# A two-layer retention decoder on eight cores: a new order at the attention and feed-forward borders, and the first weight chunk loaded in two transfers

## The chip, the cores and the metric

The kernel runs on the eight cores of one Trainium2 chip. Two cores work on each of the four batch elements: both run the two layers on all its 512 rows, and each keeps its own half of them for the last stages. The metric is the device time of the slowest core in microseconds (us). Each core has TensorE (PE, matmuls and transposes), VectorE (DVE), ScalarE (ACT), GpSimd (POOL) and SyncE (SP, which here issues nearly all DMA transfers). Each engine works through its own queue in order, and engines wait for each other by semaphores.

## The reference

```python
x = x + attn_stack(layernorm(x))          # two layers of the lines below
for i in range(2):
    xn  = layer_norm(x, ln_gamma, ln_beta)
    q, k, v = xn @ Wq[i], xn @ Wk[i], xn @ Wv[i]           # 8 heads of 64
    y   = group_norm((q @ k.T * D) @ v, gn_gamma, gn_beta) # D: causal decay
    ret = silu(xn @ Wg[i]) * y @ Wo[i] + x
    rn  = layer_norm(ret, ln_gamma, ln_beta)
    x   = gelu(rn @ W1[i] + b1[i]) @ W2[i] + b2[i] + ret
x = x + quantised_expert(layernorm(x))    # int8 linear, silu, int8 linear
x = x + moe(layernorm(x))                 # shared MLP and routed MLP
```

x is 4 x 512 x 512. All arrays are float32.

## The kernel before, in words

Products are made in float32 precision from two parts: each operand is split into a high part (rounded to the type fp32r) and a low part (the rest), and `split_product` (lines 202 to 204) adds high x high, high x low and low x high. So every weight chunk that is loaded has to be split: `raw_in` into `w_in` and `raw_out` into `w_out`, with ACT, DVE and POOL sharing the work (high parts by ACT and POOL, low parts by DVE and POOL).

A layer of attention runs over eight items. `ITEMS` (line 34) gives them as pairs (chunk of two heads, half of the 512 rows), in the order (0,0) (1,0) (0,1) (1,1) (2,0) (3,0) (2,1) (3,1). In the text n counts the items of both layers and i those of one layer, from 0 to 7. A weight chunk holds the columns of q, k, v and g, in this order, 512 columns each. On PE an item (`attn_item`, lines 465 ff.) is: `kv_rows` (keys and values, 24 products of 256 columns), q's products, `key_turn` (transposes of the keys), `values` of the item before, `sum_turn` (y without its mean) of the item before, `attn_out` of the item before that (output product), `scores`, `key_state` (for the first half of the rows), and g's products. `turn_back` transposes the normed y of an earlier item back. Which earlier item goes where at the edges, i = 0, 1, 6 and 7, is written out by hand, on every engine.

Around these, for item n: ACT copies keys (`k_rows`), q's high part, v's high part and the keys' high part, and scales and shifts the turned x (`ln_affine`, line 869). DVE applies v's decay (line 1261), makes the low parts (`low`, line 1092), masks the scores (line 1238), sums the state (`sum_state`, line 1248), norms y (`y_sum`, lines 1205 and 1207; `y_scale`, line 1213) and rows of x (lines 1136 and 1192), gates (`gate`, line 1219), and adds outputs to the residual (`add_out`, line 1231). POOL makes powers (`y_pow`, `norm_pow`, lines 1653 and 1658), low parts of v and of the keys, and the weights' first 1024 columns (`split_in`, lines 1669 and 1678 with `round_high` in 1649).

LayerNorm of a half of x is: statistics and rows on DVE with the power on POOL between them, transposes on PE (`ln_turn`, line 330), the affine step on ACT, and `ln_split` on DVE (a cast and a low part for each two of four column blocks, lines 1153 and 1092). PE waits for it in `x_ready`, two blocks at a time.

The feed-forward runs over the same eight items: four heads `ffn_head` (12 products each), GELU on ACT, rounding on POOL and low parts on DVE, and `ffn_out`. Its first two items take along what is left of attention: `sum_turn`, `attn_out` and `turn_back` of the last two items, and LayerNorm of the second half of x.

At the start SP issues, in this order: the first half of x in two transfers, weight chunk 0 (1 MB), the second half of x (0.5 MB), six small constants, chunk 1, the first output chunks and b2. PE runs warm-up products (line 798) until x is normed.

## Time and profile before

| | us |
|---|---|
| median of three runs | 525.06 |
| all runs | 525.06, 524.17, 575.23 |
| the profiled execution | 523.64 |
| its span on the slowest core, first to last instruction | 521.9 |
| spans of the eight cores | 520.5 to 521.9 |

| engine | busy share of the span |
|---|---|
| PE (products and transposes) | 95% |
| DVE | 68% |
| POOL | 47% |
| ACT | 40% |

The profile is one execution, read on the slowest core. Times in it count from the start of the span. A matmul's row shows its modelled end, so that back-to-back rows overlap. In square brackets a row names how long the engine was idle just before it and what released it. The granted clock is the share of TensorE's full clock of 2.4 GHz that the chip allowed in a stretch; its two levels are 1.00 (2.4 GHz) and 0.50 (1.2 GHz).

### The profile page before, as it was taken

What the parts mean: (1) busy time and instruction counts of PE and PEld (TensorE: products, weight loads), DVE (VectorE), ACT (ScalarE), POOL (GpSimd) and SP (SyncE); (2) the same over time, 40 slices, a digit from 0 to 9 for tenths busy, and PEclk for the clock granted to TensorE, in tenths of its full rate; (3) what the DMA queues carried; (4) which work ended last, traced back from release to release, by engine and by line L of the source; (5) the groups of instructions that cost most, each with busy time, mean ns of one, the idle gap of its engine ahead of it and who ended that gap; (6) DMA issues with size and microseconds to landing.
All of it is one profiled execution on the core that took longest, in us unless ns stands there. A gap on an engine that the chain in (4) does not pass through costs nothing.

```text
span 521.9 us, 8809 instructions; the slowest of 8 cores (520.5 to 521.9 us)
## 1 busy us (share of the span) xinstructions
PE 498.3 (95%) x3511; PEld 439.2 (84%) x3514; DVE 352.5 (68%) x579; ACT 207.2 (40%) x395; POOL 243.3 (47%) x178
## 2 busy tenths in 40 slices
PE   8799999999999999999999999999999888999997
PEld 3688998987999998989999888999986545999986
DVE  5667666767666264677666676577487995699883
ACT  3244555473433133445445645143431641342320
POOL 1522752683453365226725742652563701574751
PEclk9899999999999999999999999999999999999999
DMA  8603202524223002023007384204023000063521
GB/s 232 199 2 102 102 1 70 175 82 153 89 82 100 21 0 82 1 75 101 29 1 242 105 257 150 95 7 157 1 82 121 1 1 1 6 238 121 181 103 40
DMA packets 10344, 47.07 MB, mean 90 GB/s; under 512 B 1728, under 2 KB 2112, under 8 KB 5952
## 3 DMA queue, kind: packets, MB, share of 16 engines
q1 hardware_dynamic: 10016, 46.42, 27.3%
q8 instruction: 28, 0.46, 0.4%
q10 hardware_dynamic: 288, 0.09, 0.1%
q14 instruction: 12, 0.10, 0.1%
HBM read 45.99 MB, written 0.52 MB: 89 GB/s over the span
## 4 chain that ended last, share of the span: by engine, by line
PE 75%; DVE 10%; POOL 5%; issue 4%; ACT 3%; DMA 2%; SPq 0%; POOLq 0%; ACTq 0%; DVEq 0%
PE bank L202 22%; PE bank L204 21%; PE bank L203 21%; PE bank L439 2%; PE bank L396 2%; DMA raw_in<-wa_attn_dram 2%; DVE x_rows L1136 1%; PE bank L423 1%; POOL w_in L1669 1%; POOL y_rstd L1653 1%; POOL rstd L1658 1%; PE bank L383 1%; ACT w_out L859 1%; ACT x_affine L869 1%; DVE x_turned L1092 1%
## 5 line engine op out<-in xcount | busy, mean ns | idle before, releaser
L202 PE MATMUL bank<-x_turned,w_in 128*128 128x256 f32 x528 | 151.7, 287 | 2.3 <-DVE x_turned L1092 1.8
L203 PE MATMUL bank<-x_turned,w_in 128*128 128x256 f32 x528 | 149.4, 283 | 0.0
L204 PE MATMUL bank<-x_turned,w_in 128*128 128x256 f32 x528 | 149.4, 283 | 0.0
L202 PEld LDWEIGHTS bank<-x_turned,w_in 128*128 128x128 f32 x528 | 101.2, 192 | 5.8 <-issue 2.5
L1649 POOL TENSOR_TENSOR ffn_hidden<-hidden,one 128x512 fp32r<-128x512 f32 x41 | 51.4, 1257 | 111.7 <-ACT hidden L977 76.0
L203 PEld LDWEIGHTS bank<-x_turned,w_in 128*128 128x128 f32 x528 | 101.2, 192 | 0.7
L204 PEld LDWEIGHTS bank<-x_turned,w_in 128*128 128x128 f32 x528 | 101.2, 192 | 0.0
L1092 DVE TENSOR_TENSOR ffn_hidden<-hidden,ffn_hidden 128x512 fp32r<-128x512 f32 x41 | 53.8, 1322 | 48.0 <-POOL ffn_hidden L1649 48.0
L202 PE MATMUL bank<-w_out,ffn_hidden 128*128 128x512 f32 x164 | 64.8, 395 | 0.0
L203 PE MATMUL bank<-w_out,ffn_hidden 128*128 128x512 f32 x164 | 64.0, 390 | 0.0
L204 PE MATMUL bank<-w_out,ffn_hidden 128*128 128x512 f32 x164 | 63.9, 390 | 0.0
L1678 POOL TENSOR_TENSOR w_in<-raw_in,w_in 128x1024 fp32r<-128x1024 f32 x24 | 62.2, 2590 | 1.9
L977 ACT ACTIVATE hidden<-bank,params 128x256 f32<-128x256 f32 x64 | 30.2, 474 | 69.4 <-PE bank L204 69.3
L1649 POOL TENSOR_TENSOR w_in<-raw_in,one 128x1024 fp32r<-128x1024 f32 x24 | 46.3, 1930 | 14.3 <-DMA raw_in<-wa_attn_dram 8.9
L1092 DVE TENSOR_TENSOR w_in<-raw_in,w_in 128x1024 fp32r<-128x1024 f32 x24 | 43.8, 1827 | 4.6 <-ACT w_in L853 2.6
L202 PE MATMUL bank<-w_in,x_turned 128*128 128x256 f32 x128 | 38.1, 298 | 4.5 <-DVE x_turned L1092 4.4
L859 ACT ACTIVATE w_out<-raw_out 128x1024 fp32r<-128x1024 f32 (+2 forms) x25 | 30.0, 1199 | 26.5 <-PE bank L204 26.5
L1092 DVE TENSOR_TENSOR w_out<-raw_out,w_out 128x1024 fp32r<-128x1024 f32 (+2 forms) x27 | 36.9, 1366 | 1.5 <-ACT w_out L859 1.4
L204 PE MATMUL bank<-w_in,x_turned 128*128 128x256 f32 x128 | 36.8, 287 | 0.0
L203 PE MATMUL bank<-w_in,x_turned 128*128 128x256 f32 x128 | 36.7, 287 | 0.0
L204 PEld LDWEIGHTS bank<-w_out,ffn_hidden 128*128 128x128 f32 x164 | 30.8, 188 | 6.7
L202 PEld LDWEIGHTS bank<-w_out,ffn_hidden 128*128 128x128 f32 x164 | 30.9, 188 | 6.1 <-issue 0.4
(234 smaller groups left out, 910.4 us busy)
## 6 DMA issues: line engine op xcount, KB each, us to landing
raw_in<-wa_mlp_dram SPq DMA_DIRECT2D x9, 1024.0 KB, 7.3
raw_in<-wa_attn_dram SPq DMA_DIRECT2D x8, 1024.0 KB, 6.8
raw_in<-wa_ffn_dram SPq DMA_DIRECT2D x8, 1024.0 KB, 9.5
raw_out<-wb_ffn_dram SPq DMA_DIRECT2D x8, 1024.0 KB, 6.5
raw_out<-wb_mlp_dram SPq DMA_DIRECT2D x9, 512.0 KB, 4.9
raw_out<-wb_attn_dram SPq DMA_DIRECT2D x8, 256.0 KB, 3.3
quant_area_attn<-quant_w_dram SPq DMA_DIRECT2D x1, 1024.0 KB, 7.0
quant_area_attn<-x_rows_dram SPq DMA_DIRECT2D x1, 1024.0 KB, 13.2
```

The lines of the kernel that those rows point to most:

```text
L202: pe.matmul(out_, wh, vh, start=start, stop=False)
L203: pe.matmul(out_, wh, vl, start=False, stop=False)
L204: return pe.matmul(out_, wl, vh, start=False, stop=stop)
L383: mm = pe.matmul(bank[4][:, 0:4 * HEAD], kR[:, part, t, :], v, start=(t, part) == (0, 0), stop=(t, part) == (HT - 1, 1))
L396: mm = pe.matmul(bank[2 + r][:, j * HALF:HALF + j * P], kT[rows, n % 2, kp, keys], qT[rows, n % 2, qp, rest], start=(kp, qp) == (0, 0), st ...
L423: mm = pe.matmul(o[:, rest], vH[:, n % 2, t, r, :, :].rearrange("p s n -> p (s n)"), S_diag[:, r, 0, cols], start=t == 0 and h == 0, stop= ...
L439: mm = pe.matmul(bank[5][:, at_:at_ + HEAD], yT[:, r, t * P:(t + 1) * P], centre[:, :], start=True, stop=True)
L859: act.activation(WB[:, g % 2, 0, 0:n], rawB[:, g % 2, 0:n], ACT.Copy).then_inc(s["wb_hi"], 1)
L977: act.activation(hid[:, ft, :], bank[ft][:, 0:HALF], ACT.Gelu_apprx_tanh, bias=b1[:, l * CHUNKS + c, ft:ft + 1]).then_inc(s["f_gelu"], 1)
L1092: return dve.tensor_tensor(dst, full, f(hi), ALU.subtract)
L1649: return pool.tensor_tensor(hi, full, one[:, 0:1].to_broadcast([P, n]), ALU.mult)
L1678: pool.tensor_tensor(WA[:, g % 2, 1, 0:WSPLIT], rawA[:, g % 2, 0:WSPLIT], f(WA[:, g % 2, 0, 0:WSPLIT]), ALU.subtract).then_inc(s["wa_lo_fi ...
```

## The change

What it does, by place:

- Start. Chunk 0 comes in two transfers, k's and v's columns first (signal `raw_kv`), then q's and g's (`raw_in0`). The second half of x is loaded after the constants and chunk 1. Ten warm-ups instead of eighteen stand ahead of the first product. ACT makes the high part of k and v, then the affine step, then the high part of q and g; DVE makes the low part of k and v, `ln_split`, the low part of q and g, and then norms the residual. k's and v's products wait for their own columns only. ACT makes the high part of chunk 1's first columns, which POOL made before. Statistics of the second half of x move on DVE behind the keys' low part of item 0.
- Items 0 and 1 of layer 0. `key_state(0)`, `sum_state(0)`, and the state's high and low parts go from item 0 into item 1.
- Item 1 of both layers. `ln_split` of x's second half goes ahead of the norm of y on DVE, and ACT squares y before it splits `w_out`.
- Items 6 and 7. `values` of the item before goes ahead of q's products; `attn_out(12)` (n of layer 1; 4 of layer 0) is no longer cut in two in item 6; `turn_back` goes into g's products of item 6; `attn_out` goes between the two row tiles of `kv_rows` in item 7; `sum_turn` goes ahead of the scores in item 7; LayerNorm's rows go ahead of q's low part on DVE; splits of weights move on ACT, DVE and POOL.
- First feed-forward item. The order on PE is head 0, `sum_turn`, head 1, `turn_back` of item 6, heads 2 and 3, `turn_back` of item 7, `attn_out` of item 6. The sum of the last item goes to bank 4 instead of bank 5. ACT, DVE and POOL follow this order; ACT's split of `w_out` goes from behind GELU 2 to the end, and DVE gates item 7 ahead of its low parts.
- Turn into quantisation. The first transposes wait for two GELUs fewer.

The diff, cut to its core:

```diff
@@ sync @@
-            load_in(0)
-            sp.dma_start(X[:, HT:TT, :], x_rows[:, HT:TT, :]).then_inc(s["x_loaded2"], 16)
+            sp.dma_start(key_value_roles(rawA[:, 0, :]), key_value_roles(wa_attn[0])).then_inc(s["raw_kv"], 16)
+            sp.dma_start(query_gate_roles(rawA[:, 0, :]), query_gate_roles(wa_attn[0])).then_inc(s["raw_in0"], 16)
...
             load_in(1)
+            sp.dma_start(X[:, HT:TT, :], x_rows[:, HT:TT, :]).then_inc(s["x_loaded2"], 16)
@@ tensor: attn_item @@
-                if h == 0:
+                if n == 0:
+                    pe.wait_ge(s["wa_lo_first"], 1)
+                elif h == 0:
                     weights_in(g)
...
-                kv_rows(g, h, i in (0, 2), n - 2 if 2 <= i < NI - 1 else -1)
-                if i == NI - 1:
-                    attn_out(n - 2)
+                kv_rows(g, h, i in (0, 2), n - 2 if 2 <= i < NI - 1 else -1, n - 2 if i == NI - 1 else -1)
+                if i >= NI - 2:
+                    values(n - 1)
...
+                if n == 0:
+                    pe.wait_ge(s["wa_lo_rest"], 1)
+                if n == 1:
+                    key_state(0)
                 role(g, h, 0, "a_q")
-                amid = 1 <= i < NI - 1
-                if amid:
+                if 1 <= i < NI - 2:
                     values(n - 1)
...
-                if 2 <= i < NI - 1:
+                if 2 <= i < NI - 2:
                     attn_out(n - 2, (0,))
-                if 1 <= i < NI - 1:
+                if i >= 1:
                     sum_turn(n - 1)
                 if 2 <= i < NI - 1:
-                    attn_out(n - 2, (1,))
+                    attn_out(n - 2, (1,) if i < NI - 2 else range(HT))
...
-                    role(g, h, 3, "a_g")
+                    gate_role(g, h, n - 1 if i == NI - 2 else -1)
@@ tensor: ffn_item, quant_turn, start @@
+                    if i == 0 and ft == 0:
+                        sum_turn(n)
                     if i == 0 and ft == 1:
-                        sum_turn(n)
-                    if i == 0 and ft == 2:
-                        attn_out(n - 1)
+                        turn_back(n - 1)
                     if i == 0 and ft == 3:
                         turn_back(n)
+                        attn_out(n - 1)
...
-                pe.wait_ge(s["f_gelu"], FT * LAYERS * NI)
+                pe.wait_ge(s["f_gelu"], FT * LAYERS * NI - (0 if h else 2))
...
-            warm_up(bank[0], 18)
+            warm_up(bank[0], 10)
@@ scalar @@
+                act.wait_ge(s["raw_kv"], 16)
+                act.activation(key_value_roles(WA[:, 0, 0, :]), key_value_roles(rawA[:, 0, :]), ACT.Copy).then_inc(s["wa_hi_first"], 1)
+                act.wait_ge(s["consts_loaded"], 16 * CONSTS)
+                ln_affine(0, 0, ATTN_LN_BANKS)
                 act.wait_ge(s["raw_in0"], 16)
-                act.activation(WA[:, 0, 0, 0:WSPLIT], rawA[:, 0, 0:WSPLIT], ACT.Copy).then_inc(s["wa_hi_first"], 1)
-                act.activation(WA[:, 0, 0, WSPLIT:2048], rawA[:, 0, WSPLIT:2048], ACT.Copy).then_inc(s["wa_hi_rest"], 1)
+                act.activation(query_gate_roles(WA[:, 0, 0, :]), query_gate_roles(rawA[:, 0, :]), ACT.Copy).then_inc(s["wa_hi_rest"], 1)
...
+                if n == 0:
+                    act.wait_ge(s["raw_in1"], 16)
+                    act.activation(WA[:, 1, 0, 0:WSPLIT], rawA[:, 1, 0:WSPLIT], ACT.Copy).then_inc(s["wa_hi_first"], 1)
...
+                if i >= NI - 2:
+                    y_copy(n - 1)
+                if i == NI - 2:
+                    split_out(chunk_of(2 * l, SPLIT_OUT_ATTN[i]))
...
                     if i == 0 and ft == 2:
-                        split_out(chunk_of(2 * l + 1, SPLIT_OUT_FFN[i]))
+                        y_affine(n)
                     if i == 0 and ft == 3:
-                        y_affine(n)
                         gated_hi(n)
+                        split_out(chunk_of(2 * l + 1, SPLIT_OUT_FFN[i]))
@@ vector @@
+                if i == NI - 1:
+                    add_out(n - 2, "a_out", "a_added")
+                    dve.wait_ge(s["a_added"], HT * pairs_before(n - 1))
+                    ln_stats(2 * l + 1, 0)
                 dve.wait_ge(s["k_copied"], n + 1)
...
+                if n == 1:
+                    sum_state(0)
...
+                if n == 1:
+                    state_low(0)
+                if n == 0:
+                    dve.wait_ge(s["x_loaded2"], 16)
+                    input_stats(HT, resid(1), range(HT))
...
+                if i == 1:
+                    ln_split(2 * l, 1)
+                if i >= 1:
+                    y_sum(n - 1)
...
-                if i == 1:
-                    ln_split(2 * l, 1, (0,))
-                    y_scale(n - 1)
-                    ln_split(2 * l, 1, (2,))
...
                 if i == 0:
+                    y_sum(n)
                     gate(n - 1)
                     gated_low(n - 1)
-                    y_sum(n)
+                    y_scale(n)
                     split_in(chunk_of(2 * l + 1, SPLIT_IN_AT[i]))
-                    y_scale(n)
+                    gate(n)
+                    gated_low(n)
...
                     if i == 0 and j == 0:
-                        gate(n)
                         split_out_half(chunk_of(2 * l + 1, SPLIT_OUT_FFN[i]), 0)
-                        gated_low(n)
                         split_out_half(chunk_of(2 * l + 1, SPLIT_OUT_FFN[i]), 1)
@@ gpsimd @@
                 if i >= 1:
                     y_pow(n - 1)
+                if i == NI - 2:
+                    split_in_high(chunk_of(2 * l, SPLIT_IN_AT[i + 1]))
...
-                if i in SPLIT_IN_AT:
+                if i == 0:
+                    split_in_high(chunk_of(2 * l + 1, SPLIT_IN_AT[i]))
+                    y_pow((l + 1) * NI - 1)
+                    split_in_low(chunk_of(2 * l + 1, SPLIT_IN_AT[i]))
+                elif i in SPLIT_IN_AT:
                     split_in(chunk_of(2 * l + 1, SPLIT_IN_AT[i]))
-                if i == 0:
-                    y_pow((l + 1) * NI - 1)
```

## Rows read from the trace of the kernel before

**Rows 1.** The page, part 1: busy us of each engine, share of span, instructions.

```profile
PE 498.3 (95%) x3511; PEld 439.2 (84%) x3514; DVE 352.5 (68%) x579; ACT 207.2 (40%) x395; POOL 243.3 (47%) x178
```

**Rows 2.** Waits of PE, whole run: us in total, times, longest.

```profile
PE bank L202 <- DVE x_turned L1092: 6.2, 9, 1.8
...
PE bank L624 <- ACT hidden L977: 0.6, 1, 0.6
```

**Rows 3.** Waits of PE at the border of layer 0, 100 to 131 us.

```profile
PE bank L202 <- DVE x_turned L1092: 0.9, 2, 0.5
PE bank L330 <- DVE x_rows L1136: 0.7, 1, 0.7
PE bank L202 <- DVE y_gated_parts L1092: 0.5, 1, 0.5
```

**Rows 4.** Timeline 0 to 16: start, us, engine, line, out<-in, count [idle before <-releaser].

```profile
1.65 0.42 SPq L273 DMA_DIRECT2D raw_in<-wa_attn_dram  x1
...
9.14 4.05 PE L798 MATMUL bank<-warm 128*128 128x512 bf16 x18
10.34 1.06 ACT L846 ACTIVATE w_in<-raw_in 128x1024 fp32r<-128x1024 f32 x1 [7.19 <-DMA raw_in<-wa_attn_dram]
...
11.43 2.36 DVE L1092 TENSOR_TENSOR w_in<-raw_in,w_in 128x1024 fp32r<-128x1024 f32 x2 [1.93 <-ACT w_in L846]
...
15.00 0.36 PE L202 MATMUL bank<-w_in,x_turned 128*128 128x256 f32 x1 [1.81 <-DVE x_turned L1092]
```

**Rows 5.** Windows: stretch, length; busy us of each engine; granted clock; DMA.

```profile
22.25:32.12 9.87, 8.54 (x73) 8.08 (x72) 7.87 (x19) 3.64 (x9) 4.22 (x4) 1.00 0.03 9
16.73:20.12 3.39, 3.39 (x19) 3.39 (x17) 0.63 (x3) 0.39 (x1) 3.28 (x2) 0.50 1.05 253
```

**Rows 6.** Timeline 15 to 41, the first two items and the third's beginning.

```profile
15.84 1.28 DVE L1166 BATCH_NORM_STATS2 stats<-resid 128x6 f32<-128x512 f32 x2
...
16.76 1.89 POOL L1649 TENSOR_TENSOR w_in<-raw_in,one 128x1024 fp32r<-128x1024 f32 x1 [8.94 <-DMA raw_in<-wa_attn_dram]
...
27.07 0.59 DVE L1248 TENSOR_REDUCE state_sum<-bank 64x64 f32<-64x128 f32 x2 [1.06 <-PE bank L383]
...
29.05 1.01 DVE L1092 TENSOR_TENSOR attn_work<-state_sum,attn_work 128x128 fp32r<-128x128 f32 x1 [0.33 <-ACT attn_work L955]
...
31.20 0.28 PE L423 MATMUL bank<-attn_work 128*128 128x256 f32 x1
...
33.95 1.93 ACT L869 ACTIVATE x_affine<-bank,params 128x256 f32<-128x256 f32 x4
...
36.71 0.42 DVE L1205 TENSOR_REDUCE y_square_sums<-y_squares 128x4 f32<-128x256 f32 x1 [2.19 <-ACT y_squares L895]
...
38.56 0.42 DVE L1213 TENSOR_TENSOR y_rows<-bank,y_rstd 128x256 f32<-128x256 f32 x1 [0.17 <-POOL y_rstd L1653]
...
40.99 0.38 PE L446 MATMUL bank<-ident,y_rows 128*128 128x128 f32 x2
```

**Rows 7.** Timeline of PE in layer 1, beginning of item 2.

```profile
225.88 0.36 PE L202 MATMUL bank<-w_in,x_turned 128*128 128x256 f32 x1 [0.70 <-DVE x_turned L1092]
```

**Rows 8.** Timeline 102 to 129, the border of layer 0.

```profile
102.31 1.00 DVE L1136 TENSOR_SCALAR x_rows<-resid,mean_var,rstd 128x512 f32<-128x512 f32 x2 [0.81 <-POOL rstd L1658]
...
115.77 1.92 ACT L859 ACTIVATE w_out<-raw_out 128x2048 fp32r<-128x2048 f32 x1 [0.87 <-PE bank L204]
...
118.84 1.40 DVE L1092 TENSOR_TENSOR w_out<-raw_out,w_out 128x1024 fp32r<-128x1024 f32 x1
...
122.23 1.27 DVE L1231 TENSOR_TENSOR resid<-resid,bank 128x512 f32<-128x512 f32 x2
...
126.06 2.22 POOL L1649 TENSOR_TENSOR ffn_hidden<-hidden,one 128x512 fp32r<-128x512 f32 x2
126.12 2.44 DVE L1136 TENSOR_SCALAR x_rows<-resid,mean_var,rstd 128x512 f32<-128x512 f32 x2 [0.81 <-POOL rstd L1658]
...
128.70 1.07 PE L330 MATMUL bank<-ident,x_rows 128*128 128x128 f32 x8 [0.74 <-DVE x_rows L1136]
```

161 lines of the change are left out of this document (92 added, 69 removed).

## Prediction

> **What bounds the kernel now.** The page first: TensorE (PE) is busy for 95% of the span [rows 1], so a change of order can win only where PE waits or where its clock is low. The view of PE's waits over the whole run shows how little that is: the two largest entries that this change aims at are 6.2 us in nine waits for the normalised x (x_turned), and 0.6 us ahead of the quantisation's transposes [rows 2]. The same view cut to one attention/feed-forward border shows three groups of waits there, 2.1 us in all [rows 3]. Last the timeline of the start: PE's first product stands at 15.00 [rows 4], and for 3.39 us right behind it the granted clock is 0.50, its lower level of 1.2 GHz [rows 5]. So there are four places: the start, the second half of x in each layer (items 1 to 2), the border of each layer, and the turn into quantisation.
>
> **Start, first product.** Chunk 0 is issued at 1.65 and ACT, waiting for its landing, starts at 10.34: 8.7 us for 1 MB [rows 4]. k's and v's columns are the first 0.5 MB of it, at the same place in SP's queue. Below, they land after half that time, at 6.0; above, with the whole, at 10.3. I take the middle, 8.2. ACT's high part (1.06) then ends at 9.3; PE's transposes are done by 9.14, where the warm-ups start, so the affine step can follow at once. DVE's low part is half of 2.36, to 10.45. Half the affine step (1.93 for four, [rows 6]) is done by 10.3. From the end of DVE's low parts (11.43 + 2.36 = 13.79) to the first product took 1.21; so it now stands at 10.45 + 1.21 = 11.7, which is 3.3 earlier. Landing at 10.3 would make it 13.8; landing early makes it 11.5 at best, since the transposes set the affine step. Ten warm-ups of 4.05/18 us end at 11.4 and leave PE 0.3 us idle, where 1.81 lay before.
>
> **Start, clock.** The lower clock followed that 1.81 us wait. 3.39 us at half speed cost 1.7; I take 1.6 back (0 if the clock falls all the same). The second half of x is ready 1.2 after the first and holds PE for about 0.3. So k, v and q end 3.3 + 1.6 - 0.2 = 4.7 earlier. q's and g's columns cost nothing: landing at 10.3 like the whole chunk now, their high part on ACT (behind the affine step) and low part on DVE (behind ln_split) end near 14, and q comes at 15.
>
> **Start, DVE's queue.** From q's low part (22.25) to v's decay of item 1 (32.12) DVE was busy 7.87 of 9.87 us [rows 5]. From this list sum_state (0.59) and state_low (1.01) leave, and the statistics of x's second half enter (1.28, and about 0.25 for the aggregates) [rows 6]: 7.8 busy. Of the 2.0 idle about half lay ahead of sum_state; I keep 1.0. The list starts at 22.25 - 4.7 = 17.55, plus 0.2 because ACT now first copies chunk 1 (1.06) before q's high part; so v's decay starts at 17.75 + 8.8 = 26.5. Now sum_state stands behind it, and values(0) on PE needs it: 26.5 + 0.42 (an estimate from the short operations of this size) + 0.59 + 0.15 = 27.65, against 31.20. PE, 4.7 ahead, waits there for some 1.5 us: a wait for DVE that was not there. What ACT's copy waits for, chunk 1, was there by 16.76 with x's second half in front of it [rows 6]; without these 0.5 MB it should land about 2 earlier, before ACT asks at 15.7.
>
> **x's second half.** Before, the affine step started 2.75 after values(0) (31.20 to 33.95); the key transposes between them waited for v's decay, which is now done by then, so I take 0.45 less, an estimate: 2.3, and 29.95. It ends at 31.9. The two DVE pairs no longer have the norm of y between them: they end at 32.1 and 33.2, while PE, still on scores and the gate, asks for them near 33 and 33.7. y's sum, power and scale took 38.56 + 0.42 - 36.71 = 2.27 [rows 6]; behind the pairs they end at 35.45, and turn_back(0) follows at 35.6 against 40.99. Since PE is ready for it near 34.5, a wait of 1 us is left, but the place is 5.4 earlier. From then on order and work are those of before up to item 6. So the start gives **5.4** (3 with the landings at their upper bounds, 7 with no wait on DVE).
>
> **The second layer** has the same step and the same wait (0.70 at 225.88, [rows 7]). From affine step to turn_back(0) was 7.04 (33.95 to 40.99), and is now 35.6 - 29.95 = 5.65: **1.35** (0 to 1.4).
>
> **Border, once per layer.** Items 6 and 7 on PE hold the same work in another order. Three of the moves cost: turn_back(5) inside the gate of item 6 comes before y_scale is done (about 0.5); values(6) no longer stands between q and scores(7), so the way q_hi, k_hi, k_low is open (an estimate from three such short steps: 0.35); attn_out(5) inside kv just meets gated_low(5). The split of w_out's chunk 3 moves ahead of q_low (0.7 on DVE, under values and q). On POOL, split_in_high waits for the gate of item 6 with diag_low(6) behind it, which values(6) needs 3 us later: free. SP's loads behind these splits go out earlier, into queues with nothing due. LayerNorm's rows now come well ahead of their transposes, but the affine step stands behind both diag_hi, so the feed-forward starts within 0.3 of before. There attn_out(6) goes behind the fourth head. ACT's w_out split needs it out, and now stands behind the fourth head, turn_back(7), y_affine and gated_hi: it started at 115.77 and starts near 117.2 (twelve products, a transpose and the hops later, less 0.2). Its 1.92 and DVE's two halves are unchanged; from the first half (118.84) to add_out (122.23) took 3.39 with one gated_low between, which has gone ahead: 3.0. So add_out comes at 117.2 + 1.92 + 3.0 = 122.1 against 122.23, and from there to PE's LayerNorm transposes at 128.70 nothing changes: 6.5 us of add, statistics, power and rows [rows 8]. PE arrives there earlier by all the waits it was spared and stands for some 2 us in one piece. The waits move; I count **0.2** per layer, 0.4 (bounds: all 2.1 gained, or 0.5 lost).
>
> In that chain the rows step takes 2.44, beside POOL's rounding of the hidden values (2.22), and 1.00 where POOL is not at work [rows 8]. The Trainium skill (GPSIMD Engine Reference, section 1, Specifications) has the reason: GpSimd shares its SBUF interfaces with VectorE. By it POOL, which still holds both roundings back until it has done LayerNorm's power, slows the rows again; were they apart, 1.4 per layer would be won on top.
>
> **Quantisation.** quant_turn(0) waits for two of the last four GELUs fewer: the 0.6 [rows 2] goes, and the last feed-forward product still has 5 us of other products ahead of it. **0.6** (0 to 0.6).
>
> **Sum.** 5.4 + 1.35 + 0.4 + 0.6 = 7.75. The profiled execution took 523.64 (span 521.9 and 1.7 around it): 515.9. The runs shown have their lowest at 524.17 and their median at 525.06, 0.5 to 1.4 above it; I add 0.6: **516.5**.
>
> **Rivals.**
> A, the forecast: 516.5, by itself 514.5 to 518.5. Chance 0.62.
> B, the border wins too: DVE and ACT finish ahead of PE at the LayerNorm transposes, so the 2.1 us of waits go in both layers: 516.5 - 2 x 1.9 = 512.7. For it: DVE idles in much of the border. Against: the last chain of [rows 8] has no slack and starts no earlier. 0.14.
> C, the clock: the new waits on PE (2 us at each border) are as long as the 1.81 after which the clock fell to 0.50 [rows 4, 5]. Once per layer that costs another 1.6: 519.7. Against: from 22.25 to 32.12 PE stood for 1.3 us in several waits, and the clock stayed at 1.00 [rows 5]. 0.13. The Trainium skill (TensorE: Matmul & The Clock Gate, part 1) speaks for it: the low clock is the default and only activity lifts it; it also speaks against ten warm-ups in place of eighteen.
> D, the split transfer does nothing: both halves share the queue's engines and k and v land with the rest at 10.3; first product 13.8, start 3.2 instead of 5.4: 518.7. 0.08.
> E, slower: x's second half, now issued behind chunk 1, lands late. DVE asks for it after k_low, near 18.3, and all of DVE's in-order queue stands behind it (chunk 1's low part, both masks). Each us past 18.3 costs one; it decides at 18.3 + 7.75, about 26, from which the kernel is slower than before, and by 2% at 36.5. Against: chunk 1 was there by 16.76 behind it; the two only swap. 0.03, of which 0.02 over 2%.
>
> **Range and chances.** 512.0 to 520.5: it takes in B's time, D's and C's, and leaves out the better half of B and what C or D give together. 2% (about what a measurement of this kernel can tell from no change) is 10.5 us from the median. Faster by more (under 514.6): B and a little of A, 0.16. Slower by more: 0.02. Within: 0.82.
>
> **What would show it.** The first product near 11.7 with the clock at full behind it; a PE wait of 1.5 at values(0) for DVE's sum_state, and one at turn_back(0) near 35.6; no wait for x_turned in items 2 of either layer; one long wait, near 2 us, at the LayerNorm transposes (line 330) of each border in place of four; no wait at quant_turn(0). The forecast is wrong if k and v land after 9, if line 330 waits under 1 us, or if a granted clock of 0.5 shows up behind any of the new waits.

## The result, and the profile after

The changed kernel took 522.18 us (median of 9 runs, 520.01 to 549.4), the kernel before, beside it, 524.78 us. The ratio is 0.994 with a 95% interval of 0.9926 to 0.9954: faster by 0.6%, well within 2%. In some executions the four cores of one die run at a lower granted clock and the whole takes some per cent longer; ratios and counts below leave these out, and without them the two medians are 521.57 and 524.69, which is 3.1 us. The forecast was 516.5 us with a range of 512.0 to 520.5: the sign was right, the gain of 7.75 us was not, and the time lies outside the range. The profiled execution of the changed kernel took 520.16 us against 523.64 before; so 3.5 us is what the two traces have to explain.

The page's part 1 of the changed kernel, and its view of PE's waits (us in total, times, longest), which answer to [rows 1] and [rows 2]:

```profile
PE 496.1 (96%) x3506; PEld 438.1 (85%) x3506; DVE 356.5 (69%) x579; ACT 209.0 (40%) x396; POOL 241.9 (47%) x177
```

```profile
PE bank L343 <- DVE x_rows L1178: 3.1, 2, 1.5
PE bank L210 <- DVE x_turned L1135: 2.1, 3, 1.3
PE bank L447 <- DVE attn_work L1135: 1.9, 2, 0.9
PE bank L447 <- DVE state_sum L1294: 1.6, 1, 1.6
```

The wait for the normalised x fell from 6.2 us in nine pieces to 2.1 in three, and the waits for y_gated and for the last GELUs are gone, as the change means. But three entries take their place: 3.1 us for LayerNorm's rows (the transposes, now line 343; 1.5 before), 1.6 for the state's sum, and 1.9 for attn_work at line 447, which is values(7) of each layer. The first two were forecast, the third was not.

Where the time went is read best from landmarks on PE: turn_back(0) and turn_back(8) (line 446 before, 472 after), the LayerNorm transposes of each border (330, 343) and the first of the quantisation's transposes (624, 649). The timeline of PE has these rows; first those of the kernel before that [rows 6] and [rows 8] don't show, then those after:

```profile
226.67 0.38 PE L446 MATMUL bank<-ident,y_rows 128*128 128x128 f32 x2
314.46 1.06 PE L330 MATMUL bank<-ident,x_rows 128*128 128x128 f32 x8 [0.74 <-DVE x_rows L1136]
383.35 0.87 PE L624 MATMUL bank<-ident,quant_area_attn 128*128 128x128 f32 x6 [0.56 <-ACT hidden L977]
```

```profile
36.53 0.44 PE L472 MATMUL bank<-ident,y_rows 128*128 128x128 f32 x2
...
125.34 1.06 PE L343 MATMUL bank<-ident,x_rows 128*128 128x128 f32 x8 [1.52 <-DVE x_rows L1178]
...
221.69 0.44 PE L472 MATMUL bank<-ident,y_rows 128*128 128x128 f32 x2
...
311.73 1.06 PE L343 MATMUL bank<-ident,x_rows 128*128 128x128 f32 x8 [1.54 <-DVE x_rows L1178]
...
379.89 1.03 PE L649 MATMUL bank<-ident,quant_area_attn 128*128 128x128 f32 x8
```

The change of each distance between two landmarks is what the stretch gained or lost. From turn_back(0) to the first transposes, for example, it was 128.70 - 40.99 = 87.71 and is 125.34 - 36.53 = 88.81.

| stretch on PE | forecast | measured |
|---|---|---|
| start to turn_back(0) | -5.4 | -4.46 |
| to the transposes of border 0 | -0.2 | +1.10 |
| to turn_back(8) in layer 1 | -1.35 | -1.62 |
| to the transposes of border 1 | -0.2 | +2.25 |
| to the quantisation's transposes | -0.6 | -0.73 |
| to the end of the span (521.9, 518.4) | 0 | -0.04 |
| sum | -7.75 | -3.50 |

Layer 1 and the quantisation came within 0.3 us of the forecast. The start fell short by 0.9, and the two borders lost 3.35 us where 0.4 was to be won. Now the start, in the timeline of the slowest core (core 5 in this profile):

```profile
9.89 1.06 ACT L871 ACTIVATE w_in<-raw_in 128x1024 fp32r<-128x1024 f32 x1 [6.74 <-DMA raw_in<-wa_attn_dram]
...
13.42 0.36 PE L210 MATMUL bank<-w_in,x_turned 128*128 128x256 f32 x1 [1.26 <-DVE x_turned L1135]
...
17.18 1.05 ACT L940 ACTIVATE w_in<-raw_in 128x1024 fp32r<-128x1024 f32 x1
...
29.23 0.35 PE L447 MATMUL bank<-attn_work 128*128 128x256 f32 x1 [1.62 <-DVE state_sum L1294]
...
31.13 1.02 ACT L897 ACTIVATE x_affine<-bank,params 128x256 f32<-128x256 f32 x2
```

k's and v's columns were there at 9.89, hardly ahead of the whole chunk before (10.34, [rows 4]), and the first product stands at 13.42, not 11.7. The other cores tell another story: the same ACT row starts at 7.61 to 8.35 on six cores and at 9.25 on core 2, and the first product at 11.43 to 11.95 and 12.78. The slowest core is the one with the latest landing.

The border of layer 0, timeline 98 to 126 of the same core, for [rows 8]:

```profile
98.80 2.38 POOL L1720 TENSOR_TENSOR w_in<-raw_in,w_in 128x1024 fp32r<-128x1024 f32 x1
98.93 2.26 DVE L1253 SCALAR_TENSOR_TENSOR y_var_eps<-y_square_sums,decays 128x4 f32<-128x4 f32 x1
101.11 0.56 DVE L1284 TENSOR_TENSOR bank<-bank,causal 128x384 f32<-128x384 f32 x1
...
102.84 0.38 PE L447 MATMUL bank<-attn_work 128*128 128x256 f32 x1 [0.93 <-DVE attn_work L1135]
...
104.92 0.36 PE L210 MATMUL bank<-x_turned,w_in 128*128 128x256 f32 x1 [0.43 <-DVE x_turned L1135]
...
114.05 1.91 ACT L887 ACTIVATE w_out<-raw_out 128x2048 fp32r<-128x2048 f32 x1
...
118.87 1.28 DVE L1277 TENSOR_TENSOR resid<-resid,bank 128x512 f32<-128x512 f32 x2
...
122.70 2.22 POOL L1700 TENSOR_TENSOR ffn_hidden<-hidden,one 128x512 fp32r<-128x512 f32 x2
122.76 2.43 DVE L1178 TENSOR_SCALAR x_rows<-resid,mean_var,rstd 128x512 f32<-128x512 f32 x2 [0.81 <-POOL rstd L1709]
```

The second row is the find. The scalar_tensor_tensor on 128x4 numbers, the second half of y_sum(6), took 2.26 us; at 14 of its 16 places in this trace it takes 0.16, and the other long one stands at the same place in layer 1 (284.11). It ends at 101.19, POOL's subtraction of the weight chunk at 101.18. The change put y_sum(6) ahead of both masks of item 7, so the masks start at 101.11 and values(7) waits 0.93 us, which it did not before. The affine step stands behind the masks, and the first head (line 210), which waits 0.43 us for the split of x in both kernels, comes later with it.

One thing more is in the windows of the same core, around border 1 (columns as in [rows 5]):

```profile
286.00:290.00 4.00, 2.73 (x20) 2.07 (x18) 3.02 (x7) 3.12 (x8) 2.41 (x3) 1.00 0.00 0
290.00:294.00 4.00, 3.89 (x21) 3.92 (x21) 1.32 (x3) 2.20 (x3) 2.23 (x2) 0.57 0.55 180
294.00:298.00 4.00, 4.00 (x36) 4.00 (x36) 1.67 (x5) 2.39 (x5) 2.70 (x2) 1.00 0.96 268
```

PE was busy for 2.73 of 4 us from 286 to 290, with the two waits in it, and right behind them the granted clock fell to its lower level (0.50, which is 1.2 GHz, for most of the next 4 us, 0.57 in their mean). Below, a fall is such a stretch at 0.50. In this profile cores 1 and 3 have a fall at border 0, cores 2, 4, 5 and 7 at border 1; the distance from turn_back(5) or turn_back(13) to the transposes is 36.72 to 36.79 us without it and 37.94 to 38.08 with it. A fall costs 1.2 us. Before, that distance was 35.04 (93.66 to 128.70), with turn_back(5) 0.6 later in PE's order.

### The profile page after: what moved, and what is told of

Same layout as the page of the kernel before. It is cut to its first block, busy times and chain, and to the rows that moved or that the text cites. A ratio compares the mean times of both kernels' runs of the same rounds, so it can differ in the third digit from the quotient of the medians.

```text
span 518.4 us, 8793 instructions; the slowest of 8 cores (515.8 to 518.4 us)
## 1 busy us (share of the span) xinstructions
PE 496.1 (96%) x3506; PEld 438.1 (85%) x3506; DVE 356.5 (69%) x579; ACT 209.0 (40%) x396; POOL 241.9 (47%) x177
## 4 chain that ended last, share of the span: by engine, by line
PE 78%; DVE 10%; issue 5%; ACT 2%; POOL 2%; DMA 2%; SPq 0%; POOLq 0%; ACTq 0%; DVEq 0%
PE bank L210 22%; PE bank L212 22%; PE bank L211 21%; PE bank L463 3%; PE bank L420 2%; DMA raw_in<-wa_attn_dram 2%; PE bank L447 1%; DVE x_rows L1178 1%; PE bank L343 1%; PE bank L407 1%; DVE w_in L1135 1%; PE bank L472 1%; PE bank L391 1%; PE bank L450 1%; POOL ffn_hidden L1700 1%
## 5 line engine op out<-in xcount | busy, mean ns | idle before, releaser
L1135 DVE TENSOR_TENSOR ffn_hidden<-hidden,ffn_hidden 128x512 fp32r<-128x512 f32 x41 | 55.1, 1352 | 46.8 <-POOL ffn_hidden L1700 46.8
L1732 POOL TENSOR_TENSOR w_in<-raw_in,w_in 128x1024 fp32r<-128x1024 f32 x23 | 59.9, 2602 | 1.5
L1700 POOL TENSOR_TENSOR w_in<-raw_in,one 128x1024 fp32r<-128x1024 f32 x23 | 44.4, 1929 | 8.5 <-PE bank L212 4.8
L210 PE MATMUL bank<-w_in,x_turned 128*128 128x256 f32 x128 | 37.2, 291 | 1.5 <-DVE x_turned L1135 1.3
L211 PE MATMUL bank<-w_in,x_turned 128*128 128x256 f32 x128 | 36.1, 282 | 0.0
L212 PE MATMUL bank<-w_in,x_turned 128*128 128x256 f32 x128 | 36.1, 282 | 0.0
## 6 DMA issues: line engine op xcount, KB each, us to landing
raw_out<-wb_mlp_dram SPq DMA_DIRECT2D x9, 512.0 KB, 5.0
raw_in<-wa_attn_dram SPq DMA_DIRECT2D x2, 512.0 KB, 8.7
```

The costliest lines, as they stand in the source:

```text
L210: pe.matmul(out_, wh, vh, start=start, stop=False)
L211: pe.matmul(out_, wh, vl, start=False, stop=False)
L212: return pe.matmul(out_, wl, vh, start=False, stop=stop)
L1135: return dve.tensor_tensor(dst, full, f(hi), ALU.subtract)
L1700: return pool.tensor_tensor(hi, full, one[:, 0:1].to_broadcast([P, n]), ALU.mult)
L1732: pool.tensor_tensor(WA[:, g % 2, 1, 0:WSPLIT], rawA[:, g % 2, 0:WSPLIT], f(WA[:, g % 2, 0, 0:WSPLIT]), ALU.subtract).then_inc(s["wa_lo_fi ...
```

## The experiments

The kernels ran in three groups, 1 to 4, 5 to 8 and 9 to 12, each on one chip beside the kernel before. The chips differ: there the kernel before took 526.18, 530.11 and 535.32 us. So times are compared as ratios to it; 0.001 is 0.52 us, and the changed kernel's own 0.994 is the mark.

**1. The small operation behind the masks**

```diff
-                if i >= 1:
+                if 1 <= i < NI - 1:
                     y_sum(n - 1)
                 if i == NI - 1:
                     mask_scores(n, 0)
                     mask_scores(n, 1)
+                    y_sum(n - 1)
```

> Only edit of the changed kernel: in item 7 DVE does the sum of y's squares of item 6 (a reduce and a scalar_tensor_tensor of 128x4) behind both masks instead of ahead of them. Theory S (the small operation is held up): in the changed kernel that scalar_tensor_tensor took 2.26 us beside POOL's subtraction of 2.38 us, against 0.16 at the other places, and masks, diag, the wait of values(7) (0.93 us) and the affine step stand behind it. Then masks(7) start 1.8 us earlier, the wait at values(7) goes, and the distance from turn_back(5) to the LayerNorm transposes of the second half falls from 36.74 us by 1.2 to 1.8 per layer: 2.4 to 3.6 us less in all, near 519. Rival C (clock): the waits behind the masks are also what lets the clock fall on six of the eight cores; without them it doesn't, and another 1.2 us comes back: near 518. Rival W (the chain of w_out, add and rows sets the LayerNorm transposes whatever the masks do): the distance stays within 0.3 us of 36.74, the wait at the transposes grows from 1.5 to some 3 us, and the time stays at 522.

518.77 us, ratio 0.9858 (0.9841 to 0.9875): 4.3 us less than the changed kernel by the ratios. The distance from turn_back(5) to the transposes is 35.1 to 35.2 on all cores, 1.6 less, in both layers, and no core has a fall at a border (six of sixteen borders had one in the profile of the changed kernel). Its timeline on core 0:

```profile
99.72 2.39 POOL L1721 TENSOR_TENSOR w_in<-raw_in,w_in 128x1024 fp32r<-128x1024 f32 x1
100.16 0.57 DVE L1284 TENSOR_TENSOR bank<-bank,causal 128x384 f32<-128x384 f32 x1 [1.06 <-PE bank L420]
...
101.54 0.59 DVE L1253 SCALAR_TENSOR_TENSOR y_var_eps<-y_square_sums,decays 128x4 f32<-128x4 f32 x1
```

The masks now go while POOL is at work and aren't slowed (0.57). The small operation starts 1.82 us behind POOL's instead of 0.13 and still ends with it: 102.13 and 102.11. From turn_back(0), or turn_back(8), to the transposes it is now 87.14 to 87.27 us on all cores, against 87.69 to 87.81 in the kernel before: with this one operation out of the way the new border gains 0.5. Theory S holds, and C agrees with it; rival W is out.

**2. POOL's operation moved instead**

```diff
                     pool.wait_ge(s["ln_rows"], 2 * (2 * l + 1) + 2)
+                    split_in_rest(chunk_of(2 * l, SPLIT_IN_AT[i]))
...
                 if i == NI - 1:
-                    split_in_rest(chunk_of(2 * l, SPLIT_IN_AT[i]))
                     diag_low(n)
```

> Only edit of the changed kernel: in item 7 POOL subtracts the second half of the weight chunk (2.38 us) ahead of v's low part instead of behind it, right after LayerNorm's rows; DVE's order is as in the changed kernel. If theory S is right and it is POOL's subtraction that holds up the small operation (and not its place in DVE's queue), it is now held only until POOL's operation ends, some 0.6 us instead of 2.1, masks start 1.6 earlier, and the gain is like that of moving the sum: 2.4 to 3.2 us, near 519 (518 with the clock kept). POOL's power of y and its low diagonal also come some 0.7 us earlier. If the small operation is slow for a reason of its own (its wait on the reduce before it), it still takes over 2 us and the time stays at 522. Rival W: masks earlier, time unchanged.

518.46 us, ratio 0.9864 (0.9842 to 0.9887), the distance 35.1. With DVE's order untouched the gain is the same. Core 0:

```profile
95.66 2.38 POOL L1720 TENSOR_TENSOR w_in<-raw_in,w_in 128x1024 fp32r<-128x1024 f32 x1 [1.12 <-DVE x_rows L1178]
...
97.44 0.61 DVE L1253 SCALAR_TENSOR_TENSOR y_var_eps<-y_square_sums,decays 128x4 f32<-128x4 f32 x1
97.97 0.55 DVE L1284 TENSOR_TENSOR bank<-bank,causal 128x384 f32<-128x384 f32 x1
```

Again it ends with POOL's: 98.05 and 98.04. So it is neither the operation nor its place in the queue, but what POOL is doing when it starts.

**3. One transfer again**

```diff
-            sp.dma_start(key_value_roles(rawA[:, 0, :]), ...).then_inc(s["raw_kv"], 16)
-            sp.dma_start(query_gate_roles(rawA[:, 0, :]), ...).then_inc(s["raw_in0"], 16)
+            load_in(0)
...
-                act.wait_ge(s["raw_kv"], 16)
+                act.wait_ge(s["raw_in0"], 16)
```

> Only edit of the changed kernel: the first weight chunk comes in one transfer of 1 MB again, at the same place in the queue; the order of the engines stays. In the changed kernel k's and v's columns were there at 7.6 to 9.9 us on the eight cores, in the kernel before the whole chunk at 9.4 to 11.0. Theory of the forecast (the split transfer brings k and v ahead): first products go from 11.4 to 13.4 us to 13 to 14.5, and the time is 1 to 2 us longer, 523 to 524, if the slowest core had its gain too. Rival D (on the core that ends last the split does nothing): within 0.5 us of the changed kernel, 522, since the slowest core's k and v landed at 9.9 us.

525.16 us, ratio 0.9983 (0.9966 to 1.0001): 2.3 us more than the changed kernel. ACT's first copy starts at 9.60 to 10.54 on the eight cores, the first product stands at 13.12 to 14.06, and on three cores the clock is at 0.50 from 14.4, 14.7 and 15.0 on, as it was behind the first product on two cores of the kernel before. The split transfer earns its 2 us; rival D is out, though on the slowest core of one profile it looked right.

**4. The border in its old order, the rest as changed**

Items 6 and 7 of the attention and item 0 of the feed-forward as in the kernel before, on all engines (the reverse of those parts of the diff shown ahead).

> The changed kernel with items 6 and 7 of the attention and item 0 of the feed-forward in the order of the kernel before; start, second half of x, and quantisation as changed. By the distances between landmarks the start gave 4.4 us, the second layer 1.6 and the turn into quantisation 0.7, while each border cost 1.1 net and a fall of the clock 1.2 on most cores. Theory S with C: without the new border 6.7 us stay of the gain: 518.0, 3.5 to 4 us faster than the changed kernel, and the clock falls at no border. Theory without C (falls come whatever the order is): 519.5. Rival (the new border is neutral, as forecast, and the loss lies elsewhere): 522.

519.80 us, ratio 0.9871 (0.9855 to 0.9887), which is 518.0 at 524.78: the number expected. From turn_back(0) to the transposes it is 87.6 us, and no core has a fall at a border. The rest of the change is thus worth 6.8 us, and the new border took back 3.6 of them. In this order, too, the small operation runs into POOL's, but near its end and behind the masks, as on core 0:

```profile
98.50 2.41 POOL L1705 TENSOR_TENSOR w_in<-raw_in,w_in 128x1024 fp32r<-128x1024 f32 x1 [1.12 <-DVE x_rows L1163]
...
100.67 0.26 DVE L1238 SCALAR_TENSOR_TENSOR y_var_eps<-y_square_sums,decays 128x4 f32<-128x4 f32 x1
```

**5. The changed kernel again**

No edit; the second chip.

> The changed kernel as it is, for comparison with the runs beside it on one chip. All theories: 0.994 of the kernel before, as in the first measurement (about 522 where that has 525). By clock theory C, the slowest core has one to three stretches at the lower clock (at scores(0), values(0) or behind the border's waits).

527.44 us beside 530.11, ratio 0.9936 (0.9917 to 0.9955). Landmarks as in the first profile: turn_back(0) at 34.98 to 36.35, 36.75 to the transposes, two falls at borders.

**6. LayerNorm's rows without POOL beside them**

```diff
                 if i == 1:
                     norm_pow("ln", 2 * (2 * l + 1) + 2)
+                    pool.wait_ge(s["ln_rows"], 2 * (2 * l + 1) + 3)
```

> Only edit of the changed kernel: in item 1 of the feed-forward POOL waits for LayerNorm's rows before it rounds the hidden values, so the rows step on DVE no longer runs beside it. In the changed kernel the rows took 2.43 us beside POOL's rounding (1.00 without it), and PE waits 1.52 for them at the transposes. Theory P (the rows step is the last link of that chain and POOL slows it): rows 1.00, the wait at the transposes falls from 1.52 to about 0.1, the distance from turn_back(5) to those transposes by 1.4 per layer, 2.8 us less in all: 0.9887 of the kernel before. Rival V (POOL's rounding, now 1 us later, becomes the next wait: hidden's low part and the product that needs it): PE waits there instead and under 1 us in all is won, 0.993. Rival U (the rows are slow for another reason): nothing changes, 0.994.

525.84 us, ratio 0.9933 (0.9912 to 0.9954): nothing that can be measured. The rows of experiments 6, 7 and 8 are of cores 0 to 3. Core 3:

```profile
121.19 1.00 DVE L1178 TENSOR_SCALAR x_rows<-resid,mean_var,rstd 128x512 f32<-128x512 f32 x2 [0.81 <-POOL rstd L1709]
122.27 2.04 POOL L1700 TENSOR_TENSOR ffn_hidden<-hidden,one 128x512 fp32r<-128x512 f32 x2 [1.12 <-DVE x_rows L1178]
...
123.34 2.11 DVE L1135 TENSOR_TENSOR ffn_hidden<-hidden,ffn_hidden 128x512 fp32r<-128x512 f32 x2 [1.15 <-POOL ffn_hidden L1700]
...
126.67 0.36 PE L210 MATMUL bank<-x_turned,w_in 128*128 128x256 f32 x1 [0.52 <-DVE x_turned L1135]
```

The rows took 1.00 instead of 2.43, and the transposes came 1.4 earlier (35.33 against 36.75 from turn_back(5)). But the low parts of hidden wait for POOL's rounding, which moved back by the same, and the split of x stands behind them on DVE: PE now waits 0.52 for it, and from the transposes to turn_back(8) it is 97.43 against 96.40 in experiment 5. 1.0 of the 1.4 went back. Rival V.

**7. Unread products where PE waits**

```diff
+                if n == 1:
+                    warm_up(bank[6], 6)
                 if 1 <= i < NI - 2:
                     values(n - 1)
...
                 if i == NI - 1:
+                    warm_up(bank[0], 4)
                     values(n)
```

> Only edit of the changed kernel: products whose result nobody reads are put on PE where it waits, six (1.35 us) ahead of values(0) and four (0.9 us) ahead of each layer's values(7); the work and its order stay. Theory C (the clock falls because PE stands still there): no stretch at the lower clock behind values(0) and behind the border's waits; each fall that goes is worth 1.2 us, and the slowest core had one or two: 1.2 to 2.4 less than the changed kernel, 0.990 to 0.992 of the kernel before. Falls behind scores(0) on cores where the second chunk lands late stay. Rival (falls come from elsewhere, a limit of the die): falls as often as in the changed kernel, time the same or up to 0.7 us longer, 0.994 to 0.995.

525.96 us, ratio 0.9904 (0.9883 to 0.9925), 1.7 us less than the changed kernel beside it (0.9936), though the two intervals overlap, so by time alone it isn't shown. First a case without the products: core 1 of experiment 2, where nothing fills the wait at values(0); a row of its timeline and two of its windows.

```profile
28.41 0.35 PE L447 MATMUL bank<-attn_work 128*128 128x256 f32 x1 [1.62 <-DVE state_sum L1294]
```

```profile
30.00:33.00 3.00, 3.00 (x16) 2.92 (x14) 1.78 (x5) 2.35 (x6) 0.00 (x0) 0.50 0.00 0
33.00:36.00 3.00, 3.00 (x30) 2.89 (x30) 2.76 (x8) 1.40 (x3) 1.01 (x1) 1.00 0.02 5
```

Then core 2 with the products, the same views:

```profile
25.47 1.47 PE L826 MATMUL bank<-warm 128*128 128x512 bf16 x6
...
27.24 0.35 PE L447 MATMUL bank<-attn_work 128*128 128x256 f32 x1 [0.30 <-DVE state_sum L1297]
```

```profile
29.00:32.00 3.00, 3.00 (x32) 2.86 (x30) 2.37 (x6) 2.86 (x7) 0.00 (x0) 1.00 0.00 0
```

At 0.50 PE got 16 matmuls done in 3 us, at 1.00 32. One core proves little, as a wait doesn't always bring a fall; so here is the count over the profiles (all cores, but cores 0 to 3 alone for 6, 7 and 8; 10 and 12 are left out). Falls behind values(7): 14 in 64 passes where the wait stands (the changed kernel, experiments 3, 5, 6 and 8); none in 80 where it is gone (1, 2, 4, 9, 11) and none in 8 with the products. Falls behind values(0): 13 in 56 without the products (the changed kernel, 1 to 6 and 8), none in 20 with them (7, 9, 11). Theory C, then: where the wait is removed the falls go too. That unread products alone keep them away rests on few passes, the 8 at values(7) above all.

**8. The second chunk's copy behind q's and k's**

```diff
-                if n == 0:
-                    act.wait_ge(s["raw_in1"], 16)
-                    act.activation(WA[:, 1, 0, 0:WSPLIT], ...).then_inc(s["wa_hi_first"], 1)
...
                 if i == 0:
                     k_hi(n)
+                if n == 0:
+                    act.wait_ge(s["raw_in1"], 16)
+                    act.activation(WA[:, 1, 0, 0:WSPLIT], ...).then_inc(s["wa_hi_first"], 1)
```

> Only edit of the changed kernel: in item 0 ACT copies the second weight chunk behind q's and k's high parts instead of ahead of q's. In the changed kernel scores(0) waits 0.5 us on cores where that chunk is there by 15.8 us and 1.3 to 2.2 us, followed by a fall of the clock in some, where it lands up to 1.7 us later; turn_back(0) stands at 35.1 to 36.5. Theory L (a late landing of the second chunk holds the slowest core): scores(0) at 18 us and turn_back(0) at 34.5 to 35.5 on all cores, 1 to 2 us less on the slowest: 0.990 to 0.992 of the kernel before. Rival (POOL's low part of that chunk, 2.4 us, now comes too late for item 1): PE waits about 1 us at item 1's first product and the time is the same or longer, 0.994 to 0.996.

528.22 us, ratio 0.9953 (0.9937 to 0.9969): no better, and the interval overlaps that of the changed kernel (0.9917 to 0.9955). scores(0) does come at 18.4, but item 1's first product then waits for the chunk's low part, here on core 3:

```profile
18.37 0.92 PE L420 MATMUL bank<-attn_work 64*128 64x256 f32 x12 [0.52 <-DVE attn_work L1135]
22.31 0.39 PE L210 MATMUL bank<-w_in,x_turned 128*128 128x256 f32 x1 [1.41 <-DVE w_in L1135]
```

turn_back(0) stands at 36.35 there, later than the 35.0 to 35.2 that four cores with an early chunk reach in experiment 5. The rival: the chunk is wanted by both, and its landing, not the copy's place, has to move.

**9 to 12. Put together**

Experiment 9 is 2 plus the six products of 7. Experiment 10 adds to it POOL's wait of 6 and one move on DVE:

```diff
+                if i == 1:
+                    ln_split(2 * l + 1, 1)
                 for j in range(2):
...
-                if i == 1:
-                    ln_split(2 * l + 1, 1)
                 if i:
                     add_out(m - 1, "f_out", "f_added")
```

Experiment 11 is 9 with the small loads behind the second chunk (the decays are counted apart from them, on another semaphore); 12 is 10 and 11 together. The edit of 11 is cut to its loads:

```diff
+            sp.dma_start(dec[:, :, :, :, :]..., decay).then_inc(s["qw_loaded"], 16)
+            load_in(1)
-            for dst, src in ((dec[:, :, :, :, :]..., decay),
-                             (ident2[:, :], consts[:, P:P + HEAD]), (mask[:, 0:HALF], ...),
+            for dst, src in ((ident2[:, :], consts[:, P:P + HEAD]), (mask[:, 0:HALF], ...),
...
                 sp.dma_start(dst, src).then_inc(s["masks_loaded"], 16)
-            load_in(1)
```

> The changed kernel with two of the edits tried so far: POOL's subtraction of the weight chunk ahead of v's low part in item 7 (0.9864 of the kernel before by itself), and six unread products ahead of values(0). Theory C (standing still at values(0) lets the clock fall on some cores, 1.2 us each): no stretch at the lower clock behind values(0), the slowest core 0.6 to 1.2 us earlier, 0.984 to 0.985. Rival (once the border's wait is gone the falls at the start don't set the slowest core): 0.986.

> The kernel with the early subtraction and the unread products, and two edits more, in item 1 of the feed-forward: POOL waits for LayerNorm's rows before it rounds the hidden values, and DVE splits the normalised x ahead of hidden's low parts. With POOL's wait alone the rows took 1.00 instead of 2.43 and PE's transposes came 1.42 earlier, but hidden's low parts, which then waited for POOL, stood ahead of the split of x in DVE's queue, and only 0.3 us per layer was kept. Theory V (it was DVE's order that took the gain back): with the split of x first no wait is left at the transposes nor behind them, 1.2 to 1.5 us per layer, 2.4 to 3 us in all against the kernel without these two edits: 0.979 to 0.980 of the kernel before. Rival (the product behind needs hidden's low parts and they now come too late, or w_out's split does): under 1 us in all, 0.983 to 0.985.

> The kernel with the early subtraction and the unread products; the five small loads (two masks, the stacked identity, the router, the core's own half) are issued behind the second weight chunk instead of ahead of it, only the decays stay ahead. They carry 0.24 MB in pieces of under 512 bytes to 1 KB, and between 5 and 8 us, while they are in flight, the 16 DMA engines were busy all the time on the slowest core at 143 to 162 GB/s, against 280 to 380 GB/s later. Theory M (small pieces hold up the big transfers, k's and v's columns and the second chunk): k's and v's columns 0.5 to 1 us earlier on the late cores, the second chunk there by 16 us on all cores, scores(0) waits 0.5 us on all, slowest core 0.5 to 1.5 us earlier: 0.981 to 0.984. Rival (spread between cores comes from elsewhere, 8 cores that load at once): landings spread as before and the time stays at 0.984 to 0.986.

> All edits together: early subtraction, unread products ahead of values(0), POOL's wait for the rows with the split of x ahead of hidden's low parts, and the small loads behind the second chunk. If they are independent, as all theories that hold have it, the gains add up: 0.976 to 0.979 of the kernel before, near 512 to 514 where that has 525. If the slowest core is set by the chip's clock, only part is seen: 0.980 to 0.983.

| experiment | us | ratio | 95% |
|---|---|---|---|
| 9 | 527.75 | 0.9843 | 0.9807 to 0.988 |
| 10 | 526.85 | 0.9825 | 0.9782 to 0.9868 |
| 11 | 525.94 | 0.9817 | 0.9785 to 0.9848 |
| 12 | 525.98 | 0.9798 | 0.9745 to 0.985 |

The order is the one expected, but the intervals overlap, so the ratios don't settle it; 9 and 11 came where they were expected, 10 and 12 a little above (0.979 to 0.980 and 0.976 to 0.979 were expected). This chip's clock was low in long stretches (below); the landmarks say more. In 10, on core 4, whose clock held until there, the distance from turn_back(5) to the transposes is 33.64 against 35.10 in 9, and the view of waits has none at the transposes nor behind them:

```profile
119.59 1.00 DVE L1180 TENSOR_SCALAR x_rows<-resid,mean_var,rstd 128x512 f32<-128x512 f32 x2 [0.81 <-POOL rstd L1711]
120.74 1.25 PE L343 MATMUL bank<-ident,x_rows 128*128 128x128 f32 x8
```

turn_back(8) is at 218.91 there and 220.37 in 9; less the 0.13 by which turn_back(0) differs, 1.33 us of the layer are kept (the clock dips alike between 120 and 140 in both, to 0.82 and 0.89 here and to 0.84 and 0.88 in 9, in slices of 10 us), as theory V has it. In the ratio it isn't shown: 0.9825 against 0.9843, inconclusive. In 9 ACT waited for the second chunk on five of eight cores; in 11 and 12 it waited on none, and scores(0) came at 18.1 to 18.4 on seven cores of 11 (18.2 to 20.5 on the eight of 9). So theory M holds for the second chunk. For k's and v's columns it isn't shown: they were there at 7.41 to 8.15 on seven cores (7.88 to 9.15 in 9), but one core stayed late in both 11 and 12 (9.64 and 9.96), and what holds it wasn't found. All four together are about 2% faster than the kernel before (1.5 to 2.6), and 1, 2, 4 and 9 to 12 are each faster than the changed kernel, in both of its measurements, by intervals that don't touch.

## Why the prediction was wrong

**Start, first product: mis-sized on the core that counts.** "I take the middle, 8.2" for the landing was what six cores saw (7.61 to 8.35), and their first products stand at 11.4 to 12.0 for the 11.7 forecast. But the slowest of eight cores sets the time, and the late one had 9.89 and 13.42. The bound of 10.3 was on paper, as one value for all cores, when eight cores with a spread were what had to be costed. The gain on the first product was 1.6 there, not 3.3 (15.00 before).

**Start, clock: right at its place, but one core's gain.** The granted clock is at 1.00 behind the first product on all eight cores (core 4 falls only behind scores(0), at 20.5). Experiment 3 has it fall again on three cores once the product waits. But the 1.6 us that the forecast took back were read on one core: in the kernel before, only cores 0 and 2 had a fall behind the first product (from 16.7 and 16.2 on), and cores 4 and 7, which had none at the start, stood at turn_back(0) at 39.5 and 39.6 already, against 40.99 on core 0.

**"Chunk 1 ... should land about 2 earlier, before ACT asks at 15.7": failed.** ACT asks at 15.3 to 15.8 on the six cores whose first product came at 11.4 to 12.0, and stood still for the chunk by 0.57 to 1.68 us on five of them (0, 1, 3, 4 and 7); on core 0:

```profile
16.99 1.06 ACT L940 ACTIVATE w_in<-raw_in 128x1024 fp32r<-128x1024 f32 x1 [1.17 <-DMA raw_in<-wa_attn_dram]
...
19.50 0.76 PE L420 MATMUL bank<-attn_work 64*128 64x256 f32 x9 [1.58 <-DVE attn_work L1135]
```

scores(0) then waits 0.98 to 2.09 us on these, 0.52 on the other three. Only core 6 had both in time, the first columns and the chunk, and its turn_back(0) stands at 35.13 (forecast 35.6). On cores 2 and 5 it was the first columns that came late, on the five the chunk. The one costs about as much as the other: turn_back(0) stands at 35.89 and 36.53 on the two, and at 35.77 to 36.33 on the five. The start gave 4.46 of its 5.4.

**DVE's queue, x's second half, second layer, quantisation: near, but for one wait.** The wait for the state's sum is 1.62 (forecast 1.5, though the forecast's own places, 31.20 - 4.7 and 27.65, are only 1.15 apart), and on core 6, which had its loads in time, values(0) stands at 27.81 (27.65); from values(0) to the affine step it is 1.90 (2.3); the wait of 1 us forecast at turn_back(0) isn't there; layer 1 gives 1.62 (1.35), the quantisation 0.73 (0.6).

**Border: the step that failed is "the feed-forward starts within 0.3 of before".** From turn_back(0) to the first head is 104.92 - 36.53 = 68.39; before it was 107.92 - 40.99 = 66.93:

```profile
107.92 0.36 PE L202 MATMUL bank<-x_turned,w_in 128*128 128x256 f32 x1 [0.43 <-DVE x_turned L1092]
```

That is 1.46 late, all of it behind the small operation: in experiments 1 and 2 the distance is 66.69 to 66.82 on all cores, so without the 2.26 us the step would have held. The prediction's sum for the border doesn't count y_sum at all; its second operation had taken 0.16 in the trace of before, and 0.24 at this place. What came after the head was forecast well: w_out's split 1.3 behind (1.4), 2.88 from its first half to the add (3.0), 6.47 from there to the transposes (6.5).

The rule that decides it stands in the Trainium skill (SBUF — State Buffer, Who interferes with whom): a DVE operation with two SBUF inputs and a GpSimd operation that reads SBUF take a shared pair of ports as a lock; the order of issue decides, not the shape of the operation, and the one that comes second stands until the first has ended. The rows agree to 0.02 us in all four kernels shown: 101.19 and 101.18, 102.13 and 102.11, 98.05 and 98.04, 100.93 and 100.91. The masks read PSUM and one SBUF operand, and were not slowed (0.57 beside POOL in experiment 1, 0.56 behind it in the changed kernel). The prediction used this contention once, for the rows step, where it is right (2.43 beside POOL, 1.00 apart); it did not ask it of each DVE operation that the change moves. That the 1.4 us "would be won on top" was right only with DVE's order changed too (experiment 10, against 6).

**Rival C was part of it.** It got 0.13, and the fall that it names is 1.2 of the 4.25 us missed. It named the long wait at the transposes as the place; those 1.5 us brought no fall behind them in the profile of the changed kernel. The falls at the borders came behind the wait at values(7), which wasn't forecast, with the 0.43 us of the first head behind it; others came behind scores(0), where the kernel before waits too, and in experiments 1 to 4 behind values(0), a wait that was forecast. Its price was somewhat high: 1.6 for a fall that cost 1.2. A fall on any one core can count for the whole, since the slowest core sets the time.

**Rival D** looked confirmed by the profile of the slowest core alone, and experiment 3 refutes it: without the split it is 2.3 us slower. **Rivals B and E** did not come: the last chain of [rows 8] kept its 6.47 us, and x's second half was read in time (statistics from 18.2 us on core 6).

Sum of the misses: 0.94 for the start, 1.30 for border 0, 2.45 for border 1 (1.2 of it a fall), less 0.27 for layer 1, 0.13 for the quantisation and 0.04 for the rest: 4.25 = 7.75 - 3.50.

## What to carry to other kernels

For each DVE operation that moves, look at what POOL does at the new place, and ask how many of its inputs are in SBUF (the rows step, a tensor_scalar with one, was slowed too, so one is no proof of safety): an operation of 0.16 us took 2.26 here beside one of 2.38 on POOL, and everything queued behind it paid. On several cores cost a transfer with its latest landing, not with the middle one, and read all cores before you believe the slowest. A wait of about 1 to 2 us on PE costs itself and, at two of the places here, in about a quarter of its passes 1.2 us of lower clock behind it; if it can't be removed, unread products in it may be worth their place (experiment 7, by intervals that overlap).

## What was not expected of the hardware

The lock shows no partial slowing: the same 128x4 operation took 0.16, 0.24, 0.26, 0.59, 0.61 and 2.26 us, and the only difference is how long POOL's operation still had to run. Over all cores of the fourteen profiles, 256 of these operations start beside POOL's subtraction of a weight chunk, and each ends 0.01 to 0.03 us behind it.

On the other chips PE's granted clock was below 1.00 also where PE was busy throughout, and alike for cores in pairs. A window that lies wholly in such a stretch shows 0.81 (160 to 167 us on core 0 of experiment 9), neither of the two levels named ahead. Windows of experiment 9, core 0, then cores 2 and 4:

```profile
160.00:170.00 10.00, 10.00 (x64) 9.38 (x63) 5.36 (x5) 3.70 (x5) 2.56 (x2) 0.85 0.08 28
```

```profile
150.00:160.00 10.00, 10.00 (x65) 9.38 (x64) 7.68 (x5) 3.70 (x5) 5.17 (x3) 0.86 0.23 43
```

```profile
160.00:170.00 10.00, 10.00 (x68) 9.28 (x67) 5.58 (x5) 3.70 (x5) 2.88 (x2) 1.00 0.16 43
```

Cores 0 and 1 ran at a mean of 0.959 and 0.958 over the span, 2 and 3 at 0.951, 4 and 5 at 0.967, 6 and 7 at 0.974 and 0.978; in the first profile of the changed kernel all were at 0.993 to 1.000. The kernel before took 535.32 us there against 524.78. A gain of 0.5% is then only seen beside a run of the kernel before on the same chip, or in the distances between landmarks.
